# Centring the second tile on VectorE and scaling it on ScalarE in two norms, and one copy moved between engines

**Trace summary.** One profiled execution on the slowest core, in us unless ns is written; L12 is line 12 of the kernel. 1 busy time (PEld: TensorE's weight loads), 2 busy tenths in 40 slices (PEclk: granted clock), 3 DMA queues, 4 the chain that ended last, 5 costly groups with the idle time before them and its releaser, 6 DMA issues.

```text
span 88.8 us, 1703 instructions; the slowest of 8 cores (88.1 to 88.8 us)
## 1 busy us (share of the span) xinstructions
PE 77.8 (88%) x613; PEld 62.5 (70%) x613; DVE 61.5 (69%) x185; ACT 53.9 (61%) x91; POOL 42.4 (48%) x53
## 2 busy tenths in 40 slices
PE   4999999998898879993899879799999999999900
PEld 3778897477656547783665437499999999999900
DVE  2464684878766999995994684678676357376670
ACT  5346476777574999999999982663333313333710
POOL 6500304050099989999809950057599970000000
PEclk9999999999999955599999999999999999999999
DMA  1999999999610000000000000000000000000002
GB/s 40 156 241 278 273 361 296 341 355 352 264 44 4 0 0 7 0 0 0 0 0 0 7 0 0 0 0 4 0 7 0 0 4 0 0 0 7 0 0 59
DMA packets 2247, 6.89 MB, mean 78 GB/s; under 512 B 381, under 2 KB 1021, under 8 KB 2110
## 3 DMA queue, kind: packets, MB, share of 16 engines
q1 hardware_dynamic: 2094, 6.71, 25.1%
q10 hardware_dynamic: 144, 0.07, 0.3%
HBM read 6.65 MB, written 0.13 MB: 76 GB/s over the span
## 4 chain that ended last, share of the span: by engine, by line
PE 55%; ACT 26%; DVE 12%; issue 3%; DVEq 0%
PE bank L1095 11%; PE bank L803 9%; ACT sb_w L468 8%; ACT sb_w L485 7%; PE bank L1047 6%; PE bank L1049 6%; PE bank L1048 6%; ACT sb_w L490 5%; PE bank L806 2%; DVE sb_stats L530 2%; DVE sb_z L610 1%; ACT L493 1%; PE bank L943 1%; ACT sb_slots L460 1%; PE bank L825 1%
## 5 line engine op out<-in xcount | busy, mean ns | idle before, releaser
L803 PE MATMUL bank<-sb_idle_high 128*128 128x256 bf16 x137 | 21.1, 306 | 3.4 <-ACT sb_w L485 1.8
L803 PEld LDWEIGHTS bank<-sb_idle_high 128*128 128x128 bf16 x137 | 14.8, 111 | 7.5 <-ACT sb_w L485 2.3
L519 ACT ACTIVATE sb_silu<-bank 128x256 f32<-128x256 f32 x22 | 8.4, 384 | 16.3 <-PE bank L1049 15.9
L371 POOL TENSOR_TENSOR sb_gu_low<-sb_gu_raw,sb_gu_high 128x512 fp32r<-128x512 f32 x11 | 14.1, 1278 | 0.8
L1047 PE MATMUL bank<-sb_x_high,sb_gu_high 128*128 128x256 f32 x42 | 13.4, 319 | 0.0
L1095 PE MATMUL bank<-sb_down_raw,sb_h 128*128 128x128 f32 (+1 forms) x88 | 13.2, 275 | 0.0
L777 DVE TENSOR_TENSOR sb_h<-bank,sb_silu 128x256 f32<-128x256 f32 (+2 forms) x23 | 9.3, 407 | 5.4 <-ACT sb_silu L519 5.3
L1049 PE MATMUL bank<-sb_x_high,sb_gu_low 128*128 128x256 f32 x42 | 11.9, 282 | 0.0
L1048 PE MATMUL bank<-sb_x_low,sb_gu_high 128*128 128x256 f32 x42 | 11.8, 282 | 0.0
L1095 PEld LDWEIGHTS bank<-sb_down_raw,sb_h 128*128 128x128 f32 (+1 forms) x88 | 11.7, 191 | 0.0
L1047 PEld LDWEIGHTS bank<-sb_x_high,sb_gu_high 128*128 128x128 f32 x42 | 8.0, 190 | 0.0
(11 more groups left out here) (216 smaller groups left out, 151.7 us busy)
## 6 DMA issues: line engine op xcount, KB each, us to landing
sb_gu_raw<-w_gu SPq DMA_DIRECT2D x3, 768.0 KB, 12.2
sb_down_raw<-w_down SPq DMA_DIRECT2D x1, 1536.0 KB, 18.3
sb_w_exp<-w_exp SPq DMA_DIRECT2D x1, 512.0 KB, 7.1
sb_gu_raw<-w_gu SPq DMA_DIRECT2D x1, 512.0 KB, 15.1
sb_front<-front SPq DMA_DIRECT2D x1, 384.0 KB, 8.9
sb_rows<-rows SPq DMA_DIRECT2D x1, 264.0 KB, 4.4
sb_sel_norms_raw<-sel_norms SPq DMA_DIRECT2D x1, 260.0 KB
sb_sel_lanes_raw<-sel_lanes SPq DMA_DIRECT2D x1, 256.0 KB, 7.9
```

Source lines behind the costliest of these rows:

```text
L371: pool.tensor_tensor(gu_low[:, lanes], gu_raw[:, lanes], gu_high[:, lanes].bitcast(F32), ALU.subtract).then_inc(s["w_low"], 1)
L519: nc.scalar.activation(silu[u % RING][:], gu_banks[u % 4][:, 0:SEQ], ACT.Silu).then_inc(s["silu"], 1)
L803: mm(bank[at][:, 0:SEQ], idle_high[:, 0:P], idle_high[:], start=True, stop=True)
```

**Old kernel.**

| | value |
|---|---|
| time, median of 3 (all) | 90.67 us (90.65, 92.94, 90.67) |
| profiled execution: time, span | 90.65 us, 88.8 us |
| spans of the 8 cores | 88.1 to 88.8 us |
| mean granted TensorE clock, slowest core | 0.961 |
| busy: PE, DVE, ACT, POOL | 77.8, 61.5, 53.9, 42.4 us |
| chain that ended last | PE 55%, ACT 26%, DVE 12%, issue 3% |

**Computes.**

```python
def reference(x, ...):
    x = _layernorm(x + _L0_attn_ref(x, ...))   # norm 1: causal linear attention (its own norm 0 inside)
    x = _layernorm(x + _L0_ffn_ref(x, ...))    # norm 2: top-2 of 8 experts, one 128x128 matrix each
    x = _layernorm(x + _L1_attn_ref(x, ...))   # norms 3 (inside) and 4: 16 heads, weights (1e-4 + distance)**-2
    x = _layernorm(x + _L1_ffn_ref(x, ...))    # norm 5: top-2 of 8 experts, 128 -> 352 -> 128 with SiLU
    return x

def _layernorm(x, axis=-1, eps=1e-05):
    m = jnp.mean(x, axis=axis, keepdims=True)
    v = jnp.var(x, axis=axis, keepdims=True)
    return (x - m) / jnp.sqrt(v + eps)

# in _L0_attn_ref: (q k^T * mask) v @ w_proj; the kernel merges the value and output weights, w_vp = w_v @ w_proj
```

**Modification.** In norm 4 and norm 5 VectorE subtracts the mean from tile 1 (`centred`) right after the moments and before it waits for the root; ScalarE then multiplies that tile by the reciprocal. Norm 4's offset is gone; so is VectorE's normalising of tile 1 in norm 5. ScalarE stores tile 1 after its own multiplication. The copy of `w_vp` is ScalarE's instead of VectorE's, between `qr` and `k_exp`.

```diff
--- before.py
+++ after.py
@@ -107,9 +107,9 @@
             ctx_p den xb r1 stats1 std1 rstd1 x1 x1T_p x1T x1T_dve logits0_p logits0 y_p chain0 shifted0 exp0 picked0 coef0
             z_dve z_two z_one z_one_pool z_act r2_p r2 stats2 std2 std3 rstd2 rstd3 xc x2 x2T_p x2T x2T_dve q2_p k2_p selections squares lanes_high keys_high
             lanes_low norms_p norms_high norms slots_p vg_p values gates slots_act slots_dve d_p u u_act dist logd
-            w inverse w_pool w_dve avT_p avT avT_act av_p rden1 o0 o oT_p oT oT_act out_p xb0 xb1 stats4 std4 rstd4 offset4 x3 x3_act
+            w inverse w_pool w_dve avT_p avT avT_act av_p rden1 o0 o oT_p oT oT_act out_p xb0 xb1 stats4 centred4 std4 rstd4 x3 x3_act
             x3T_p x_high x_low x3T x3T_act logits1_p logits1 chain1 shifted1 exp1 picked1 cw w_high_act w_high_pool w_low
-            gu_p silu h down_p y stats5 std5 rstd5 stored result""".split()
+            gu_p silu h down_p y stats5 centred5 std5 rstd5 stored result result_act""".split()
         s = {n: c.enter_context(nc.semaphore("s_" + n)) for n in names}
 
         first = sb("first", [P, TILES * D + COLS])
@@ -138,7 +138,7 @@
 
         ln = {n: (sb(f"stats{n}", [P, TILES, 6]), sb(f"moments{n}", [P, TILES, 2]), sb(f"var{n}", [P, TILES]),
                   sb(f"rstd{n}", [P, TILES])) for n in (0, 1, 2, 4, 5)}
-        offset4 = sb("offset4", [P, 1])
+        centred = {n: sb(f"centred{n}", [P, D]) for n in (4, 5)}
         std3, rstd3 = sb("std3", [P, TILES]), sb("rstd3", [P, TILES])
 
         r2, x2, xc, x2T = (sb(n, [P, TILES, D]) for n in ("r2", "x2", "xc", "x2T"))
@@ -399,6 +399,8 @@
             act.wait_ge(s["q_p"], 1)
             nc.scalar.activation(q_exp[:], q_bank[:, 0:SEQ], ACT.Exp, bias=col(B_Q)).then_inc(s["q_exp"], 1)
             nc.scalar.activation(qr[:], q_bank[:, 0:SEQ], ACT.Relu, bias=col(B_Q)).then_inc(s["qr"], 1)
+            act.wait_ge(s["w_vp_p"], 1)
+            nc.scalar.activation(w_vp[:], w_vp_bank[:, 0:D], ACT.Copy).then_inc(s["w_vp"], 1)
             act.wait_ge(s["kg"], 1)
             nc.scalar.activation(k_exp[:], kg[:], ACT.Exp, scale=0.5).then_inc(s["k_exp"], 1)
             act.wait_ge(s["vp_p"], 1)
@@ -506,8 +508,9 @@
             nc.scalar.activation(oT[:, 0:P], oT_banks[0][:, 0:P], ACT.Copy).then_inc(s["oT_act"], 1)
             act.wait_ge(s["stats4"], TILES + 1)
             nc.scalar.activation(ln[4][2][:], ln[4][1][:, :, 1], ACT.Sqrt, bias=col(EPS)).then_inc(s["std4"], 1)
-            act.wait_ge(s["offset4"], 1)
-            nc.scalar.activation(x3[:, 1, :], r3[1], ACT.Identity, scale=ln[4][3][:, 1:2], bias=offset4[:]).then_inc(s["x3_act"], 1)
+            act.wait_ge(s["centred4"], 1)
+            act.wait_ge(s["rstd4"], 1)
+            nc.scalar.activation(x3[:, 1, :], centred[4][:], ACT.Copy, scale=ln[4][3][:, 1:2]).then_inc(s["x3_act"], 1)
             act.wait_ge(s["x3T_p"], 1)
             nc.scalar.activation(x3T[:, 0:P], x3T_banks[0][:, 0:P], ACT.Copy).then_inc(s["x3T_act"], 1)
             act.preload_act_table_set("silu_and_others")
@@ -521,7 +524,10 @@
             act.preload_act_table_set("sqrt_and_others")
             act.wait_ge(s["stats5"], TILES + 1)
             nc.scalar.activation(ln[5][2][:], ln[5][1][:, :, 1], ACT.Sqrt, bias=col(EPS)).then_inc(s["std5"], 1)
-            act.wait_ge(s["result"], TILES)
+            act.wait_ge(s["centred5"], 1)
+            act.wait_ge(s["rstd5"], 1)
+            nc.scalar.activation(result[:, 1, :], centred[5][:], ACT.Copy, scale=ln[5][3][:, 1:2]).then_inc(s["result_act"], 1)
+            act.wait_ge(s["result_act"], 1)
             act.dma_start(out_dram[P:SEQ, :], result[:, 1, :]).then_inc(s["stored"], 16)
 
         @block.vector
@@ -563,8 +569,6 @@
             nc.vector.scalar_tensor_tensor(kg[:], k_bank[:, 0:SEQ], col(B_K), gate_two[:], ALU.add, ALU.mult).then_inc(s["kg"], 1)
             dve.wait_ge(s["kg"], 1)
             nc.vector.tensor_scalar(kr[:], kg[:], 0.5, 0.0, ALU.mult, ALU.max).then_inc(s["kr"], 1)
-            dve.wait_ge(s["w_vp_p"], 1)
-            nc.vector.tensor_copy(w_vp[:], w_vp_bank[:, 0:D]).then_inc(s["w_vp"], 1)
             dve.wait_ge(s["q_exp"], 1)
             dve.wait_ge(s["qr"], 1)
             nc.vector.scalar_tensor_tensor(q_feat[:], q_exp[:], 1.0, qr[:], ALU.min, ALU.add).then_inc(s["feats"], 1)
@@ -725,11 +729,10 @@
                 dve.wait_ge(s["out_p"], t + 1)
                 statistics(4, r3[t], t, s["stats4"])
             moments_of(dve, 4, s["stats4"])
+            nc.vector.tensor_scalar(centred[4][:], r3[1], ln[4][1][:, 1, 0:1], None, ALU.subtract).then_inc(s["centred4"], 1)
             dve.wait_ge(s["std4"], 1)
             nc.vector.reciprocal(ln[4][3][:], ln[4][2][:]).then_inc(s["rstd4"], 1)
             dve.wait_ge(s["rstd4"], 1)
-            nc.vector.tensor_scalar(offset4[:], ln[4][1][:, 1, 0:1], ln[4][3][:, 1:2], -1.0, ALU.mult, ALU.mult
-                                    ).then_inc(s["offset4"], 1)
             normalise(x3, r3[0], 4, 0).then_inc(s["x3"], 1)
 
 
@@ -787,11 +790,11 @@
                 dve.wait_ge(s["y"], TILES * (E - 1) + t + 1)
                 statistics(5, y[:, t, :], t, s["stats5"])
             moments_of(dve, 5, s["stats5"])
+            nc.vector.tensor_scalar(centred[5][:], y[:, 1, :], ln[5][1][:, 1, 0:1], None, ALU.subtract).then_inc(s["centred5"], 1)
             dve.wait_ge(s["std5"], 1)
             nc.vector.reciprocal(ln[5][3][:], ln[5][2][:]).then_inc(s["rstd5"], 1)
             dve.wait_ge(s["rstd5"], 1)
-            for t in range(TILES):
-                normalise(result, y[:, t, :], 5, t).then_inc(s["result"], 1)
+            normalise(result, y[:, 0, :], 5, 0).then_inc(s["result"], 1)
 
         @block.tensor
         def _(pe):
```

**Outcome.** The edit saved 0.75% of the run time.

The changed kernel took 89.96 us (median of 6 runs, 89.8 to 93.03). Run for run beside the kernel before, its time is 0.9925 of the time before, with a 95% interval of 0.9907 to 0.9943: about 0.68 us of 90.67 are gone. (Three of six runs of the kernel before and two of six of the changed kernel had a lower TensorE clock on some cores, and the ratio leaves these out; the others took 90.56 to 90.67 us and 89.80 to 90.03 us.) The profiled execution took 89.89 us, its span was 88.2 us.

What follows compares the result with a forecast made beforehand. The prediction took three short chains of dependent operations as the limit, with the expert stage bound by TensorE; front 0.15 to 0.2, third norm 0.15 and last norm 0.2 sum to about 0.5 us, so 90.67 becomes 90.15, range 89.8 to 90.65.

Steps and rivals of the forecast that it cites:

- the expert stage is bound by TensorE, which the change leaves alone: Expert stage between the last two norms: bound by TensorE and unchanged, so what is won ahead should reach the end.
- Norm 4: 0.15 forecast: Third norm: tile 1 starts 0.3 us earlier, but both tiles and in-order transposes are needed, so the path wins 0.15.
- The offset's 0.13 us: Third norm: the offset, which put tile 0's normalising 0.13 us behind it, goes.
- The fear that the centring would outlast the root: Both norms: VectorE's centring outlasts the root and delays the reciprocal, by 0.1 to 0.2 us; expected instead to fit, about 0.4.
- ScalarE's pass over tile 1: Third norm: starts near 55.83 instead of 56.04 and takes about 0.3 us instead of 0.46, reading memory instead of a bank.
- Norm 5: 0.2 forecast: Last norm: tile 1 ends beside tile 0; second store up to 0.26 us earlier, two stores contend a little, 0.2 won.
- Front: 0.15 to 0.2 forecast: Front: value-weight copy moved to ScalarE starts the value product about 0.1 us earlier; earlier key features add about 0.1.
- The gain at the scores: Front: VectorE's key features come up to 0.25 us earlier; the score product waits for them, adding about 0.1 us.
- The strongest way to the other side: Copy delays key exponential, centring delays both reciprocals, stores collide, each 0.1 to 0.2 us: 90.9 us, still within 2%.

**Why the prediction was right in direction and too small in parts.**

The forecast was 90.15 us, 0.52 less than before; measured were 89.96 us and about 0.68 less by the ratio of 0.9925 (0.9907 to 0.9943). It was right that the change shortens three short chains of dependent operations on the critical path and that most of the saving reaches the end; the time lay inside the forecast range. That was in part luck: one term was too small, one too large and read from a wait that was none, and a quarter of the gain came from a place that the forecast had declared untouched.

**The main cause.** The kernel is faster mainly because the chains of waits in the two norms became shorter. Of 0.74 us that the traces show between the first attention's keys and the issue of the last store, 0.25 come from norm 4, 0.21 from norm 5, 0.17 from the expert stage and 0.10 from the front. With norm 4 alone put back, the interval from its root to the first expert weight load was 2.53 us as before, against 2.28 with the change. With norm 5 alone put back, root to store took 1.23 us against 1.02. These two kernels were timed on a chip where the granted clock fell in the expert stage: with norm 4 put back the time was 0.9979 (0.9968 to 0.9989) of the time before, with norm 5 put back 0.9954 (0.9936 to 0.9972). The changed kernel was not timed there, so the time of neither part is known by itself, only its interval.

**The step that failed: "the expert stage is bound by TensorE, which the change leaves alone".** The forecast put this stage at nothing. It is bound by TensorE, but it went from 23.94 to 23.77 us at the same granted clock of 1.00 and with the same TensorE instructions. The new tiles moved all later tiles in the on-chip memory by 992 bytes a partition, among them those that TensorE reads there. The kernel before with nothing but 992 unused bytes took the new pace (3.66 to 3.72 us over the first four steps of the stage, against 3.76 to 3.77); the changed kernel with 32 unused bytes more fell back to 23.94 us; the kernel before with 32 unused bytes more needed 24.04. So where the tiles start sets this term, to the faster or to the slower side. Which of the tiles it is, and what in the memory or in TensorE's reads makes it so, stays open. The first guess, starts at multiples of 64 bytes, is refuted: of two layouts that have them, one was the fastest and one the slowest. Two layouts exactly 1024 bytes apart were equal.

The Trainium skill, "SBUF — State Buffer", section "Operand start alignment", has fp32 operands start at multiples of 4 bytes. It adds: "This is about legality, not speed". All layouts here obey the rule, and legal starts differed by up to 0.27 us in a stage of 24.

**Norm 4: 0.15 forecast, 0.25 measured.** The offset's 0.13 us was right (reciprocal to tile 0's normalising 0.33 us before, 0.20 after). Two small terms were missing. The reciprocal came 0.07 us sooner after the root's start (0.40 before, 0.33 after), although the root took as long: before, VectorE stood idle in the wait; now it is busy with the centring until the root ends. The 0.07 us came and went with the centring, in each norm when that norm alone was put back; that the idling is the reason is a reading of the traces. And tile 1 is ready in time for the second transpose: from tile 0's normalising to the second tile's copy 0.94 us in place of 1.00. The fear that the centring would outlast the root was wrong: it took 0.35 us, read from a bank, and fitted. (The forecast read the old reciprocal's end as near 55.83; it ended at 55.76.)

ScalarE's pass over tile 1 was put at about 0.3 us and took 0.40, against 0.46 before; tile 1 is finished 0.05 us after tile 0 (0.17 before), so this error cost little. The forecast had expected the gain from reading SBUF in place of a bank. The duration went with the operands instead: 0.28 us for the copy of 128x128 from a bank without a column of scales, 0.40 from SBUF with one, 0.46 from a bank with scale and bias. The Trainium skill, "ScalarE: Activation LUTs", section "What ACT_TABLE_LOAD costs", gives 186 ns and 0.833 ns an element with immediates and about 93 ns more for each operand that is a column; for 128 elements that is an estimate of 0.29, 0.39 and 0.48 us, and this trace agrees.

**Norm 5: 0.2 forecast, 0.21 measured at the issue of the last store, less at the end.** The 0.21 are 0.07 from the earlier reciprocal and 0.14 from the parallel second tile, where one term of up to 0.26, reduced by stores in each other's way, had been assumed. After the issue some of it is lost. The span ended 2.04 us after ScalarE's store issue before and 2.09 after (medians of 8 cores); over all traces it is 2.01 us where VectorE normalises both tiles and 2.09 where the work is shared, 2.03 and 2.15 in the mean, 32 cores each. From norm 5's root to the end of the span 0.13 us are won in the median and 0.09 in the mean. The forecast had expected such a loss from the two stores, now issued 0.12 us apart and no longer 0.26; that they are its cause fits these rows, but no run separates it.

**Front: 0.15 to 0.2 forecast, 0.10 measured.** The value product was to start 0.1 us earlier since its weights were copied sooner. They were (the copy began at 8.40 and ended at 8.68, where TensorE loads at 9.29), and the load still comes 1.11 us after `kg`, as before. Put back on VectorE, the copy left these 1.11 us unchanged too. The load had not waited for the copy but for TensorE's own work ahead of it; reading the short distance from a copy's end to a load as a wait was the error. The gain at the scores, from the earlier key features, was mis-sized the other way, 0.18 us for 0.1, but 0.08 of it is lost before norm 2 ends. The rows there show GpSimd's addition at 0.69 in place of 0.46 us when VectorE's falls on it, and 0.46 again with the copy put back on VectorE; that the overlap is the cause is argued from the traces, not tested by itself. The Trainium skill, "SBUF — State Buffer", section "SBUF: two separate sides", says that a VectorE operation with two SBUF inputs and a GpSimd operation that reads SBUF exclude each other for a whole instruction, and that the later one blocks. The rows agree in part: VectorE's addition, which started first, kept its 0.42 us, GpSimd's grew, and a tiny VectorE product behind it took 0.41 us, not 0.15, until GpSimd was done. But GpSimd ended 0.31 us after VectorE's addition, less than the 0.46 that it takes alone, so no wait for the whole instruction is seen.

**The strongest way to the other side** (copy delays the key exponential, centring delays the reciprocal, stores collide, 90.9 us) did not come about: the exponential started 0.52 us after `kg` both times, the reciprocal came sooner, and what was lost behind the stores' issue is near 0.1 us, less than was won ahead of it.

**What to carry to other kernels.**

Work on a whole tile that needs only the mean can be done while another engine takes the root, as long as it ends with it; here the next operation even came 0.07 us sooner, and the following scale on a second engine makes both tiles ready together. When a change adds or resizes an on-chip tile, stages that use the tiles behind it can change pace (here from 0.7% faster to 0.4% slower), so keep the layout fixed with a spacer tile before crediting a small gain to the instructions. A load that follows a copy closely need not be waiting for it: look at what the engine's own queue had in front of it. A store issued earlier by 0.2 us need not land earlier by as much: read the end of the span as well as the issue.

**What the hardware showed that was not expected.**

- The start addresses of the tiles alone moved a stage bound by TensorE between 23.77, 23.94 and 24.04 us, at a granted clock of 1.00, for shifts of 32 and 992 bytes a partition. In the fastest layout the cores themselves fall into two groups over the first four steps, 3.66 and 3.71 to 3.72 us; in the other two layouts all cores agree within 0.02 us.
- After a root of 0.29 us on ScalarE, an idle VectorE began the reciprocal 0.39 to 0.40 us after the root's start, a VectorE kept busy until then 0.33 us after it, in both norms.
- From the issue of the last of two stores of 64 KB to the end of the span it took 1.97 to 2.15 us with the issues 0.26 us apart and 2.05 to 2.43 us with 0.12 us between them (32 cores each).
- On the experiments' chip the granted clock fell from 1.00 (2.4 GHz) to a mean of 0.81, a mixture of its two levels of 1.2 and 2.4 GHz, at about 64 us in the expert stage, with TensorE fully busy from 58 us on, and a step of the stage went from 1.15 to 1.33 us. The times of the kernel before show the same fall there, so it is no effect of the change.
